# Softmax row sums of window attention: carried beside the exponentials and applied after the sum over keys

### What is the reference?

```
WS = [10, 20]                                    # 13 windows of 10, padded; 7 windows of 20
xw  = xp.reshape(Bx, nW, window, C)
qkv = (xw @ qkv_w + qkv_b).reshape(Bx, nW, window, 3, heads, hd)
q, k, v = qkv[:, :, :, 0], qkv[:, :, :, 1], qkv[:, :, :, 2]
attn = einsum('bnqhd,bnkhd->bnhqk', q * scale, k) + bias[None, None] + amask[None, :, None]
attn = softmax(attn, axis=-1)
out  = einsum('bnhqk,bnkhd->bnqhd', attn, v) @ pw + pb
```

### What does the change do?

The step "even" goes. The reciprocals of the row sums are written into new columns behind each window's exponentials, so that a cell in WD and WS has 420 columns where it had 400 (110 where it had 100). The spread carries them along and waits for the reciprocals alone. After the sum over keys VectorE multiplies WO by the spread reciprocals, one more instruction per branch and sequence. GpSimd clears the whole of WD at the start, where it cleared part. The exponential, whose code is not touched, takes WD whole, now 1320 columns. The order tables MOVED (layer 0) and MOVED1 (layer 1) are set anew on GpSimd, VectorE, TensorE, ScalarE and SyncE; their values are left out here.

```diff
-LESS_AT, EXP_AT, SUM_AT, EVEN_AT, SPREAD_AT, OUT_AT = 11.5, 12, 13, 13.5, 14, 20
+LESS_AT, EXP_AT, SUM_AT, SPREAD_AT, OUT_AT = 11.5, 12, 13, 14, 20
...
+WCELL = tuple(w * w + w for w in WIN)
+WROW = 4 * WCELL[0]
+S_AT = (0, NWIN[0] * WCELL[0])
+S_W = S_AT[1] + NWIN[1] * WCELL[1]
...
-            WD = sb0("WD", [128, 2, GROUPS, CELL])
+            WD = sb0("WD", [128, 2, GROUPS, WROW])
...
+        def cells(r, b):
+            row = WD[:, b % 2, 2].rearrange("p (w a) -> p w a", a=WCELL[0])
+            return WD[:, b % 2, 0:2, 0:WCELL[1]] if r else row
+
         def window_rows(r, b):
-            return (WD[:, b % 2, 0:2] if r else WD[:, b % 2, 2:3]).rearrange("p c (n k) -> p (c n) k", k=WIN[r])
+            return cells(r, b)[:, :, 0:WIN[r] ** 2].rearrange("p c (n k) -> p c n k", k=WIN[r])
+
+        def window_scales(r, b):
+            return cells(r, b)[:, :, WIN[r] ** 2:WCELL[r]]
+
+        def row_values(r):
+            return WM[:, r].rearrange("p (c n) -> p c n", n=WIN[r])
+
+        def wide_cells(r):
+            return WS[:, S_AT[r]:S_AT[r] + NWIN[r] * WCELL[r]].rearrange("p (w a) -> p w a", a=WCELL[r])
...
             go("wsub" + ("_v" if b < EARLY else ""),
-               eng.tensor_tensor(t, t, bc(WM[:, r], [128, 40, WIN[r]], 2), ALU.subtract))
-
-        def even(eng, go, r, b):
-            eng.wait_ge(sem["wsum"], b + 1)
-            t = window_rows(r, b)
-            go("weven" + ("_v" if b < EARLY else ""),
-               eng.tensor_tensor(t, t, bc(WM[:, r], [128, 40, WIN[r]], 2), ALU.mult))
+               eng.tensor_tensor(t, t, bc(row_values(r), [128, 40 // WIN[r], WIN[r], WIN[r]], 3), ALU.subtract))
...
-            t = WS[:, S_AT[r]:S_AT[r] + GRP[r] * k].rearrange("p (w q k) -> p w q k", w=NWIN[r], q=k)[:, lo:hi]
+            t = wide_cells(r)[:, lo:hi, 0:k * k].rearrange("p w (q k) -> p w q k", q=k)
...
-                made(sp, "weven", b, 2)
+                sp.wait_ge(sem["wsum"], b + 1)
...
-                                load(wide[:, 4 * p + s], bc(WD[rows, b % 2, p], [32, 4, CELL], 1), "wide1")
+                                load(wide[:, 4 * p + s], bc(WD[rows, b % 2, p, 0:WCELL[1]], [32, 4, WCELL[1]], 1), "wide1")
                         else:
                             n = TURN0 + (s == 3)
-                            src = WD[rows, b % 2, 2, 0:n * WIN[0] ** 2]
+                            src = WD[rows, b % 2, 2, 0:n * WCELL[0]]
                             dst = wide[:, TURN0 * s:TURN0 * s + n].rearrange("p w a -> p (w a)")
-                            load(dst, bc(src, [32, 4, n * WIN[0] ** 2], 1), "wide0")
+                            load(dst, bc(src, [32, 4, n * WCELL[0]], 1), "wide0")
...
-            go("pstep", pool.memset(WD[96:128, :, 1], 0.0))
+            go("pstep", pool.memset(WD[:], 0.0))
...
-                elif what == "even" and a[0] >= EARLY:
-                    even(pool, go, a[1], a[0])
...
-                    made(dve, "weven", b - 1, 2)
-                go(f"wmax{r}", dve.tensor_reduce(WM[:, r], window_rows(r, b), AX.X, ALU.max))
+                    dve.wait_ge(sem["wsum"], b)
+                go(f"wmax{r}", dve.tensor_reduce(row_values(r), window_rows(r, b), AX.X, ALU.max))
 
             def window_sum(b):
                 dve.wait_ge(sem["wexp"], b + 1)
                 for r in range(2):
-                    ins = dve.tensor_reduce(WM[:, r], window_rows(r, b), AX.X, ALU.add)
+                    ins = dve.tensor_reduce(row_values(r), window_rows(r, b), AX.X, ALU.add)
                 step(ins)
-                go("wsum", dve.reciprocal(WM[:], WM[:]))
+                for r in range(2):
+                    ins = dve.reciprocal(window_scales(r, b), row_values(r))
+                go("wsum", ins)
 
             def window_out(b, r):
                 made(dve, f"wpv{r}", b, len(PIECES[f"mul{r}"]))
                 if b and r == 0:
                     dve.wait_ge(sem["aux_full"], AUX["proj", b - 1] + 1)
-                wide = WS[:, S_AT[r]:S_AT[r] + GRP[r] * WIN[r]].rearrange("p (n k) -> p n k", k=WIN[r])
-                go(f"wout{r}", dve.tensor_reduce(WO[r][:], wide, AX.X, ALU.add))
+                k = WIN[r]
+                out = WO[r][:].rearrange("p (w q) -> p w q", q=k)
+                step(dve.tensor_reduce(out, wide_cells(r)[:, :, 0:k * k].rearrange("p w (q k) -> p w q k", q=k), AX.X, ALU.add))
+                go(f"wout{r}", dve.tensor_tensor(out, out, wide_cells(r)[:, :, k * k:WCELL[r]], ALU.mult))
```

More of the change, by code:

```diff
@@ L35 @@
 TURN0 = 3
-S_AT = (0, NWIN[0] * WIN[0] ** 2)
-S_W = S_AT[1] + NWIN[1] * WIN[1] ** 2
+WCELL = tuple(w * w + w for w in WIN)
+WROW = 4 * WCELL[0]
+S_AT = (0, NWIN[0] * WCELL[0])
+S_W = S_AT[1] + NWIN[1] * WCELL[1]
 BLK = 512
@@ L70 @@
 BLOCKS_AT = SEND_AT + 72
-MOVED = {'POOL': {('tail', 2): 1.4, 'mul0': 0.6, ('qk', 2): 0.3, ('less', 0): 0.2, 'mul1': -1.0, ('even', 0): 0.5, ('qk', 0): 0.6, ('qk', 1): -0.5}, 'DVE': {('even', 1): 0.4, ('tail', 1): 1.0, 'yev': 0.4, ('window', 11): 0.4, ('window', 20): -0.5, 'act': 0.5, ('window', 10): -0.5, 'mul0': 1.5, ('qk', 0): 1.2, ('tail', 3): 0.3, ('less', 1): -1.0, 'mul1': -0.2, ('window', 9): -0.4, ('qk', 2): 0.3}, 'PE': {'down_e': 1.7, ('tail', 6): -1.0, ('window', 10): 0.5, ('tail', 7): -0.5, ('window', 8): 1.1, 'sorted': -1.8, ('tail', 1): -0.5, ('tail', 0): -1.0, ('window', 6): 0.7, ('pair', 0): -0.9, ('tail', 5): -0.3, ('pair', 1): 0.3}, 'ACT': {('tail', 6): -1.1, ('tail', 2): -1.1, ('window', 3): 0.8, 'sorted': -1.3, ('window', 12): 0.6, 'silu': 1.0, ('gate', 0): -0.8, ('tail', 5): -0.8, ('window', 4): 0.7, ('gate', 1): -0.1}, 'plan': {'period': 9, 'step': 3, 'start': 1}, 'SP': {('window', 14): 3.4, ('pair', 0): 2.3, 'yev': 4.5}}
+MOVED = {'POOL': {'mul0': 0.8, ('qk', 2): 1.8, ('less', 0): 1.4, 'mul1': -1.1, ('qk', 0): -0.5, ('qk', 1): -0.3, 'send': -2.9}, 'DVE': {'yev': 0.4, ('window', 11): 0.2, ('window', 20): -0.2, 'act': 0.5, ('window', 10): -0.2, 'mul0': 1.0, ('qk', 0): 1.4, ('tail', 3): -1.5, ('less', 1): -1.3, 'mul1': -0.1, ('window', 9): -0.3, ('qk', 2): 1.3, ('less', 0): 1.3, ('window', 13): -0.1, 'route': -3}, 'PE': {'down_e': 1.2, ('tail', 6): -1.3, ('window', 10): 0.5, ('tail', 7): -0.5, ('window', 8): 1.1, 'sorted': -1.9, ('tail', 1): -0.7, ('tail', 0): -0.9, ('tail', 4): -0.6, ('window', 6): 0.7, ('pair', 0): -0.7, ('tail', 5): -1.1, ('pair', 1): 0.3, 'route': -2}, 'ACT': {('tail', 6): -0.9, ('window', 3): 1.3, 'sorted': -1.4, ('window', 12): 1.0, 'silu': 1.3, ('gate', 0): -0.5, ('window', 4): 0.4, ('tail', 4): 0.4}, 'plan': {'period': 9, 'step': 3, 'start': 1}, 'SP': {('window', 14): 3.7, ('pair', 0): 4.2, 'yev': 5.4}}
 def plan0(engine):
@@ L89, in put @@
         for item in items:
-            kind = item[0::2] if item[0] in ("window", "qk", "tail", "pair", "gate", "less", "even") else item[0]
+            kind = item[0::2] if item[0] in ("window", "qk", "tail", "pair", "gate", "less") else item[0]
             timed.append((at + moved.get(kind, 0), item))
@@ L101, in plan0 @@
             put(period * b + LESS_AT, ("less", b, r))
-            put(period * b + EVEN_AT, ("even", b, r))
         for what, at in PIECE_AT.items():
@@ L120, in plan0 @@
     return out + [item for _, item in sorted(timed, key=lambda t: t[0])]
-MOVED1 = {'DVE': {'norm_first': -1.2, 'mix1': 2.2, 'sum_first': -3.0, 'mix_first': -3.0, 'stats_first': -1.8, 'route_first': -4.3, 'hilo_first': 4.5}, 'POOL': {'hilo_first': 3.8, 'hilo': 3.4, 'get_first': -5.1, 'mag_first': 2.9, 'send_first': 1.8}, 'ACT': {'qkev_first': 0.9, 'sum1': 2.6, 'sum_first': -2.0, 'ln': -0.7, 'vev_first': 0.9, 'ln_first': -1.5, 'exp_first': 0.3, 'route_first': -4.9, 'exp': -1.4, 'scores_first': 0.3, 'woev': 2.4, 'woev_first': 1.1, 'oe_first': 0.1, 'hilo_first': 0.1, 'outev_first': 0.3}, 'PE': {'qk_first': 0.3, 'v_first': 0.8, 'qk': 0.6, 'oq_first': 0.5, 'route_first': -4.4, 'scores_first': 0.3, 'norm_first': -0.4, 'wo': 2.3, 'out_first': 1}, 'SP': {'mix1': 1.7, 'stack': -2.5, 'stack_first': 5.3}}
+MOVED1 = {'DVE': {'norm_first': -1.2, 'mix1': 2.5, 'sum_first': -3.0, 'mix_first': -2.9, 'stats_first': -1.6, 'route_first': -4.3, 'hilo_first': 4.1, 'mag_first': 1.1}, 'POOL': {'hilo_first': 3.7, 'hilo': 3.4, 'get_first': -3.2, 'mag_first': 3.3, 'send_first': 1.7}, 'ACT': {'qkev_first': 0.8, 'sum1': 2.3, 'sum_first': -2.0, 'ln': -0.9, 'vev_first': 0.9, 'ln_first': -1.6, 'exp_first': 0.3, 'route_first': -4.8, 'exp': -1.1, 'scores_first': 0.3, 'woev_first': 1.1, 'oe_first': 0.1, 'outev_first': 0.3}, 'PE': {'qk_first': 0.3, 'v_first': 0.6, 'oq_first': 0.8, 'route_first': -4.4, 'scores_first': 0.3, 'norm_first': -0.1, 'out_first': 1, 'v': 0.8, 'pv': 0.3}, 'SP': {'mix1': 2.0, 'stack': -2.6, 'stack_first': 4.3}}
 def plan1(engine):
@@ L271 @@
     "GpSimd":
-        "prod rstd xi rstd0 x1_b pstep wsub weven wpv0 wpv1 rstd1 rat emb_k emb_q lo init_p split_lo",
+        "prod rstd xi rstd0 x1_b pstep wsub wpv0 wpv1 rstd1 rat emb_k emb_q lo init_p split_lo",
     "VectorE":
```

(16 more changed lines are left out.)

### What did one profiled run look like?

The page is one execution under the profiler, slowest core; times in us unless marked ns, Lnnn a source line. Parts: engine busy times, 40 slices in busy tenths (PEclk is TensorE's granted clock), DMA queues, the critical chain, the costliest instruction groups (busy, mean ns, idle before and its releaser), DMA issues.

```text
span 1296.4 us, 16811 instructions
## 1 busy us (share of the span) xinstructions
PE 934.2 (72%) x5540; PEld 517.4 (40%) x5540; DVE 845.9 (65%) x1327; ACT 711.1 (55%) x1056; POOL 632.0 (49%) x612
## 2 busy tenths in 40 slices
PE   5476168777777524477777777778999977778874
PEld 5233135444444312122322222226999932323221
DVE  6588176766675545877678665745666676966851
ACT  3233136555544341557865767676555556676674
POOL 6367726776774264153530657653444345606220
PEclk7767589898888865568879899978999987898999
DMA  7614245544455119224123342536777551544500
GB/s 250 244 39 124 73 107 151 128 119 122 119 128 147 60 34 117 33 48 70 29 42 49 65 91 55 108 103 130 230 216 229 161 85 44 99 59 66 75 22 12
DMA packets 90643, 132.33 MB, mean 102 GB/s; under 512 B 14909, under 2 KB 54078, under 8 KB 90558
## 3 DMA queue, kind: packets, MB, share of 16 engines
q1 hardware_dynamic: 81886, 113.69, 37.2%
q0 software_dynamic: 8192, 16.79, 5.4%
q10 hardware_dynamic: 480, 0.79, 0.5%
HBM read 55.71 MB, written 33.03 MB: 68 GB/s over the span
## 4 chain that ended last, share of the span: by engine, by line
PE 32%; ACT 12%; DVE 8%; issue 5%; DMA 3%; SPq 2%; POOL 2%; ACTq 0%; DVEq 0%; POOLq 0%
ACT P L991 7%; PE PS L881 6%; PE PS L924 6%; PE PS L899 6%; PE PS L943 4%; PE PS L861 3%; DMA KS<-MAG 2%; SPq L514 2%; DVE MX L1758 2%; PE PS L847 2%; PE PS L686 1%; PE PS L681 1%; ACT MAG L991 1%; PE PS L906 1%; ACT MAG L1096 1%
## 5 line engine op out<-in xcount | busy, mean ns | idle before, releaser
L1758 DVE TENSOR_REDUCE MX<-PS 128x2 f32<-128x1024 f32 x256 | 308.5, 1223 | 126.8 <-PE PS L861 120.6
L991 ACT ACTIVATE P<-PS 128x1024 f32<-128x1024 f32 x256 | 261.9, 1023 | 145.8 <-PE PS L899 141.8
L899 PE MATMUL PS<-QS,KS 64*128 64x512 f32 x512 | 133.0, 515 | 89.0 <-ACT P L991 87.0
L881 PE MATMUL PS<-P,V 128*32 128x512 f32 x1024 | 158.7, 696 | 1.3 <-ACT P L991 1.1
L861 PE MATMUL PS<-KS,QS 62*128 62x512 f32 x512 | 131.9, 514 | 34.9 <-DVE MX L1758 25.5
L899 PEld LDWEIGHTS PS<-QS,KS 64*128 64x128 f32 x512 | 53.4, 204 | 204.1 <-ACT P L991 161.5
L1321 POOL DMA_INDIRECT A<-Y1D,POS x64 | 61.8, 966 | 100.4 <-DVE A L1495 69.5
L861 PEld LDWEIGHTS PS<-KS,QS 62*128 62x128 f32 x512 | 55.1, 213 | 117.2 <-DVE MX L1758 58.1
L780 PE MATMUL PS<-XST,WB 128*128 128x512 f32 x184 | 90.7, 617 | 2.7 <-issue 2.7
L1287 POOL DMA_INDIRECT XS0D<-XN,POS x64 | 66.1, 1033 | 44.5 <-issue 44.5
L1340 POOL DMA_INDIRECT XS1D<-XN,POS x64 | 61.5, 962 | 47.1 <-DVE MX L1758 36.6
(11 more groups left out here) (230 smaller groups left out, 2080.3 us busy)
## 6 DMA issues: line engine op xcount, KB each, us to landing
XN<-in_w SPq DMA_DIRECT2D x40, 352.0 KB, 3.5
WS<-WD SPq DMA_DIRECT2D x64, 200.0 KB
QS<-EH SPq DMA_DIRECT2D x64, 128.0 KB, 4.2
KS<-EH SPq DMA_DIRECT2D x60, 128.0 KB, 5.8
WB<-in_wb SPq DMA_DIRECT2D x23, 322.0 KB, 3.0
XS<-XS0D SPq DMA_DIRECT2D x23, 256.0 KB, 4.1
Y0D<-YE SPq DMA_DIRECT2D x23, 256.0 KB, 4.3
XS<-XS1D SPq DMA_DIRECT2D x20, 256.0 KB, 4.2
```

What stands on the lines that cost most here:

```text
L881: ins = pe.matmul(PS[32 * a:32 * a + 32, 6, :], V[:, u // 2 % 2, k, at:at + 32], P[:, m % 2, a, :], start=k == 0, stop=k == NT - 1)
L899: signal(pe.matmul(PS[:, 4 + s % 2, :], KS[rows, u % 3, hp, 128 * k:128 * k + 128], QS[rows, u % 3, hp, :], start=True, stop=True), "st")
L991: act.activation(*a, **k).then_inc(sem[name], 1)
L1758: go("mx", dve.tensor_reduce(MX[:, u % 2, t].rearrange("p (o h) -> p o h", o=2)[:, :, hp], PS[:, s % 4 - 1:s % 4 + 1, :], AX.X, ALU.max))
```

### How fast was the old version?

| | |
|---|---|
| time, median of 3 runs (lowest to highest) | 1306.88 us (1305.98 to 1308.05) |
| profiled execution: time, span | 1298.58 us, 1296.4 us |
| PE (TensorE matmul) busy | 934.2 us (72%) |
| DVE (VectorE) busy | 845.9 us (65%) |
| ACT (ScalarE) busy | 711.1 us (55%) |
| POOL (GpSimd) busy | 632.0 us (49%) |
| window attention on the timeline, first score row in WD to last sum over keys | 75.3 to about 415 us |

### Did it help?

New time over old: 0.9887, so faster.

The changed kernel takes 1291.49 us (median of 3 runs, 1290.52 to 1292.73), against 1306.88 us before: ratio 0.9887, interval 0.9857 to 0.9918.

What follows compares the result with a forecast made beforehand. The chain from scores to the sum over keys, passed between engines, sets the pace, with neither GpSimd nor TensorE full. Sixteen less nine is 7 us, plus some 6, makes 13 us: 1294 us, between 1279 and 1306 us.

Steps and rivals of the forecast that it cites:

- The main step: Layer 0's chain from scores to the sum over keys gets 2.7 us shorter per sequence, 16 us over six.
- GpSimd's freed time: On GpSimd, removing "even" and its waits frees 6.4 us per sequence, 38 us over six, as an upper bound.
- a new wait for the spread: On GpSimd, part of the freed time becomes a wait for the spread, whose issue alone takes 9.45 us.
- The tables' term: GpSimd's freed waits and the two early sequences, with new order tables, should give some 6 us more.
- The way to the other side: Expert work and next sequence's products stand ahead of the chain, layer 1's tables lose a little: 1314 us; slower 0.14.
- The added work: Two VectorE products, about 1 us per sequence, 6 us over six; wider spread, 0.5 us each, 3 us in all.

### Why the time came out as predicted, and for another reason

The forecast was 1294 us, the time 1291.49 us, and the direction was right. The main step was wrong, and the number was close by luck.

**Main cause.** The new order tables brought most of the gain, not the missing step. The kernel before with both new tables, the products of exponentials and reciprocals ("even") still on GpSimd, took 1293.38 us (ratio 0.9907). The changed kernel with the old tables took 1306.05 us, ratio 1.0007 (0.9981 to 1.0034). Of the 1.13% that the whole change gained, 0.93% came with the tables alone: layer 0's table alone gave 0.9953, layer 1's 0.9973; where in layer 1 its share lies is not shown. In layer 0's table one place is enough for a share of that size. On ScalarE the copies of the next sequence's queries, keys and values now stand ahead of the squares in the tail of the sequence before. Moving that entry alone, in the kernel before, gave 1300.66 us, ratio 0.9957. The reverse is not as clear: with the squares put ahead again in the changed kernel, layer 0 took 7.6 us longer in a trace, but the time was 1293.00 us, ratio 0.9902. So it stays open what the table's other entries give.

**The step that failed.** It said that the chain from scores to the sum over keys sets the pace, so that a spread that starts 2.7 us earlier per sequence saves 16 us over six. The start moved as forecast, from 2.7 us to 0.02 us behind the reciprocals. With the old tables it saved nothing. The pace was set by the start of the next sequence's products of queries and keys, which needs those copies. In the kernel before, the projection for the copies ended at 314.15 us, yet they ran from 316.13 to 317.80 us, behind squares that had themselves waited 2.08 us for the tail; GpSimd began the products at 318.22 us, 1.84 us after "even". The Trainium skill, page "PSUM — Partial Sum Buffer", section "Engine vs sequencer instructions", calls the queues of ScalarE, VectorE and GpSimd strict FIFO; the trace agrees, as copies whose projection had ended stood 1.98 us behind squares and an activation. A sequence took 37.0 us with "even" and without it; with the copies first and "even" kept it took 35.8 us.

The forecast judged all six sequences by the last, in which the products with the values waited 4.00 us for the spread. But the last sequence is a special case. Of the six, its products with the values are the only ones that waited for the spread in the kernel before (4.0 us, once); in the other five GpSimd came to them from the next sequence's products and other work, without a wait for the spread. So in the old order an earlier spread could shorten the end of the last sequence, not all six.

**GpSimd's freed time.** The forecast called 38 us an upper bound and expected a new wait for the spread. The bound was right, the waiter was another. With the old tables the freed 37.3 us (22.8 us of waits for the reciprocals, 14.5 us of work) came back as 31.1 us more waiting for the copies and 7.2 us more for the maxima; the wait for the spread fell from 4.0 to 2.0 us. Putting GpSimd's products back into an unread tile in the changed kernel gave 1292.25 us, 0.9918, near the 0.9887 of the change.

**The tables' term.** It was put, with the freed waits and the early sequences, at some 6 us. The tables alone took off 11.1 us by the medians (1304.47 to 1293.38 us). The way to the other side, a slower time of 1314 us given without a sum, said that layer 1's table would lose a little; that table alone gained 0.27%.

**What the missing step is worth.** Once the copies stand first, perhaps a little. With the old tables and that one entry moved, the kernel took 1300.66 us (0.9957) with "even" and 1297.62 us (0.9928) without it; with both new tables 1293.38 us (0.9907) with it and 1291.49 us (0.9887) without. That is 0.2 to 0.3%, with intervals that overlap. In the traces a sequence went from 35.8 to 35.2 us in the first pair, but from 36.0 to 36.1 us in the second. There the difference lies behind the last sequence: from its last subtraction on GpSimd to the end of layer 0 it took 65.0 us with "even" and 61.0 us without, in one trace each (63.9 us in a second trace of the same layer 0 with "even"). Six small loads that start the changed kernel's spreads 2.7 us later made it 1297.63 us (0.9944), with 12.8 us of waits for the spread. That is no measure of the missing step, as the kernel with the new tables and "even", whose spreads start as late, took 1293.38 us and waited 4.8 us. So 16 us was not the size of any gain that was seen.

**The added work.** Two products on VectorE were put at 1 us per sequence. They take 0.30 us each in the median, but in five of the eight sequences the first of them took 1.0 us, so that the pair took 1.3 us. The spread was put at 0.5 us more; its issue in the last sequence took 0.83 us more (9.45 to 10.28 us). Both estimates were a little low, and neither decides anything here.

The number was close because an overrated term (the earlier spread, 16 us) and an underrated one (the tables, 6 us for 11) cancelled.

### What carries over to other kernels?

Before a step on an engine that takes its work in order is priced as time saved, read the wait of the instruction right behind it: if that already waits for something else (1.84 us here), the step's time turns into more of that wait. Where a change comes with a new order of work, measure the order alone and the change alone; here the order alone gave 0.9907 of the time and the change alone 1.0007. Work that feeds the next round goes ahead of work that itself waits on the same engine; one such place, moved alone in the kernel before, was worth 0.43%. And a wait that stands in the last round of a loop is not multiplied by the number of rounds before the view of waits has shown how often it occurs: here the wait for the spread stood there once, with 4.0 us.

### What did the runs show of the hardware?

GpSimd's product of exponentials and values, in the main 128x400 in place in WS, took 1036 ns in the median before and 894 ns after (view by tile, min/median/max ns; first before, then after):

```profile
L497 POOL TENSOR_TENSOR WS<-WS,QKV x54: 1027/1036/1873, 216.7 to 410.8; 128x400 f32<-128x400 f32 x42, 128x600 f32<-128x600 f32 x6, 128x700 f32<-128x700 f32 x6
```

```profile
L505 POOL TENSOR_TENSOR WS<-WS,QKV x54: 889/894/1701, 212.1 to 399.6; 128x400 f32<-128x400 f32 x42, 128x600 f32<-128x600 f32 x6, 128x700 f32<-128x700 f32 x6
```

The medians are over all 54 products, of which 42 are 128x400. The difference goes mainly with the changed program: 1038 ns with the new tables alone, 952 ns at a minimum of 890 ns with the step gone and the old tables. Windows lie 420 columns apart instead of 400, tiles lie elsewhere, and the exponentials are no longer normalised; which of these matters was not tried. It saves 5.9 us of GpSimd's work (64.2 to 58.3 us).

In layer 1 the same program, with the old table, took 386.4 us in one stretch at a granted clock of 0.83 and 396.4 us at 0.81 in another execution, so that one trace of each kernel would have put the gain at 7.1 us where the medians say 15.4 us.
